# Linear attention with eight experts: outputs feature-major, denominators from scans of the key features

## The chip, the cores and the metric

The program runs on 8 cores of one Trainium2 chip. Each core takes half of one of the four sequences; nothing is exchanged between cores. The time is the device time in microseconds of the slowest core. A core has a matrix engine (PE, with its weight loads shown apart as PEld), a vector engine (DVE), a scalar engine (ACT), GpSimd (POOL) and a queue for transfers (SP). Each runs its own list of instructions in order; they meet in semaphores.

## The reference

Two branches read the layer-normalised input and are added to the input: a causal linear attention with 16 heads of 64, and a mixture of 8 experts, of which the best two count for each token.

```python
xn = layernorm(x)                                   # x: 4 x 1024 x 128
q, k, v = heads(xn @ wq.T), heads(xn @ wk.T), heads(xn @ wv.T)
phi(u) = exp(u @ omega.T - 0.5 * sum(u * u)) / sqrt(64)
kv_cumsum = cumsum(phi(k) outer v)                  # over the tokens
k_cumsum = cumsum(phi(k))
out = phi(q) @ kv_cumsum / (phi(q) . k_cumsum + 1e-6)
attention = out @ wo.T + bo
w = softmax of the top 2 of (xn @ Wr), spread over 8 experts
experts = sum_e w_e * ((silu(xn @ W1_e) * (xn @ W3_e)) @ W2_e)
result = x + attention + experts
```

## The kernel before

A core holds eight tiles of 128 tokens: four of its own, and four that come ahead of them (zeros where there are none). Products that need precision are made of three: each operand is split into a high and a low half, and high x high, low x high and high x low are added in PSUM. `three` (lines 1040 to 1043) issues them. PSUM has eight banks of 512 columns.

**First half.** For each of the eight tiles (steps 0 to 7) and each half of the heads (a unit) PE makes `raw` keys and the exponent argument, ScalarE squares, VectorE reduces the squares to norms (L815) and forms the argument (L825), ScalarE takes the exponential (L609). The same is done for the norms of the queries (L839). For the four tiles ahead GpSimd sums the features (L515) and PE multiplies them by the tokens; from these come the state before the core's own tiles (`prefix_state`) and, tile by tile, the running state (`add_to_state`, L1170), which ScalarE copies to SBUF in four pieces a tile (`take_state`, L637). PE turns the key features of the own tiles to feature-major (L1183), and VectorE copies them to `k_t` (`take_turn`, L834) in the step after. The banks 2 to 7 go round as a ring; a product waits until the one six places ahead of it has been read, by ScalarE or by VectorE. At the end of step 7 VectorE splits the query norms in two small operations (`split_q_norm`, L846 and L847).

From the routing weights on (L886) GpSimd splits w1, w3, wo and w2 into halves, a cast and a subtraction each (`split`, L456 and L458), while the steps 5 to 7 run. They are all inputs of later products.

**Second half.** The query features (L1116 to L1121, exponential L576) are made pair by pair. Then come eight pairs of heads, and beside them twelve blocks of 128 hidden units of the experts. For a pair, `scores` (L1274) multiplies key by query features for each of four tiles and two heads; VectorE masks them (L944); `outputs` multiplies query features by the running state (L1285) and masked scores by values (L1292), both token-major, with 65 columns a head, the 65th holding the sum of the key features, so that the denominator comes out beside the output. VectorE adds the constant, inverts and multiplies (`normalise`, L952 to L960). PE turns the result to feature-major (`turn_att`, L1308), and after a split (L726, L970) it goes through `output_projection`. A block of experts is `up` (two products of three, banks H and G), silu on ScalarE (L654), product on VectorE (L978), times the routing weight on GpSimd (L547), a split (L733, L985) and `down`. All lists are written out by hand in loops; the position of a call in the loop of each engine sets the order. The last pair isn't split; its part is made token-major with one product a tile (L1377) and added at the end to y, turned, and to the input (L1022, L1027).

## Time and profile before

| | us |
|---|---|
| three runs | 151.18, 152.79, 152.89 (median 152.79) |
| the profiled execution | 152.67 |
| its span on the slowest core (core 5) | 150.8 |
| spans of the eight cores | 147.9 to 150.8 |
| PE busy in the span | 139.5 (92%) |
| VectorE / ScalarE / GpSimd busy | 91.1 / 70.8 / 60.1 |

The profiled execution's own time is 1.87 us more than its span. Times in rows count from the start of the span. A row of the timeline has the start, how long the merged instructions took together, the engine, the line of the kernel, the operation, output and inputs by the program's names, the shape, and xN for N instructions in sequence; in brackets the idle time of the engine before it and who ended it. An f32 product of PE appears as two instructions; f32 products written with high and low halves appear as one. A matmul's end is modelled, so the start of the next row is the better measure of what it takes.

### The profile page before, as it was taken

The numbers are of one execution on the slowest core, as the hardware profiler recorded it, in microseconds if no ns is written. First come the engines' busy times: TensorE is split into PE (matmuls) and PEld (weight loads), VectorE is DVE, ScalarE is ACT, GpSimd is POOL, SyncE is SP. The second block draws the span as 40 slices with busy tenths as digits, with TensorE's granted clock in tenths as the row PEclk, the third lists the DMA queues.
The fourth block names the chain that finished last, engine by engine and source line by source line (L and its number), as shares of the span: only waits on it lengthen the run. The fifth ranks groups of instructions, "written<-read, shape, count | busy, mean of one in ns | idle before, by whom it ended". The sixth has DMA issues, their size and how long they took to land.

```text
span 150.8 us, 2555 instructions; the slowest of 8 cores (147.9 to 150.8 us)
## 1 busy us (share of the span) xinstructions
PE 139.5 (92%) x954; PEld 113.9 (76%) x954; DVE 91.1 (60%) x181; ACT 70.8 (47%) x132; POOL 60.1 (40%) x63
## 2 busy tenths in 40 slices
PE   6698899999999799997994999999999999999992
PEld 6576676477678688886873788879888797979881
DVE  1456989986585497785004457555484654757453
ACT  3044774786493987885635312124143231432110
POOL 6100389999910049999301220333222333213000
PEclk9999999999999999999999599999999999999999
DMA  4699991000000000013676840000000000000002
GB/s 96 176 211 328 322 289 52 2 0 0 2 0 4 0 2 4 4 20 55 131 179 125 185 126 23 0 0 0 0 4 0 0 2 0 4 0 2 0 0 70
DMA packets 9500, 9.13 MB, mean 61 GB/s; under 512 B 1136, under 2 KB 7952, under 8 KB 9488
## 3 DMA queue, kind: packets, MB, share of 16 engines
q1 hardware_dynamic: 9488, 8.97, 23.3%
q8 instruction: 7, 0.11, 0.3%
q14 instruction: 5, 0.04, 0.1%
HBM read 8.69 MB, written 0.28 MB: 59 GB/s over the span
## 4 chain that ended last, share of the span: by engine, by line
PE 72%; ACT 4%; DVE 3%; issue 1%; DVEq 0%; ACTq 0%
PE psum L1041 13%; PE psum L1043 12%; PE psum L1042 12%; PE psum L1292 9%; PE psum L1274 5%; PE psum L1285 5%; PE psum L1135 2%; PE psum L1308 2%; PE psum L1170 2%; PE psum L1183 2%; ACT state L637 1%; DVE xn L790 1%; PE psum L1121 1%; PE psum L1116 1%; PE psum L1118 1%; PE psum L1117 1%
## 5 line engine op out<-in xcount | busy, mean ns | idle before, releaser
L547 POOL TENSOR_TENSOR hid_w<-hid,expert_w 128x512 f32<-128x512 f32 x12 | 15.5, 1296 | 49.1 <-DVE hid L978 45.2
L978 DVE TENSOR_TENSOR hid<-psum,silu 128x512 f32<-128x512 f32 x12 | 8.3, 691 | 19.5 <-ACT silu L654 19.5
L733 ACT ACTIVATE hid_high<-hid_w 128x512 fp32r<-128x512 f32 x12 | 7.6, 632 | 23.8 <-POOL hid_w L547 23.8
L1292 PE MATMUL psum<-v_own,masked 128*128 128x65 f32 x128 | 15.2, 272 | 0.0
L1292 PEld LDWEIGHTS psum<-v_own,masked 128*128 128x128 f32 x128 | 14.9, 192 | 0.0
L654 ACT ACTIVATE silu<-psum 128x512 f32<-128x512 f32 x12 | 7.2, 597 | 16.4 <-PE psum L1043 16.4
L944 DVE TENSOR_TENSOR masked<-psum,causal 128x1024 f32<-128x1024 f32 x8 | 9.8, 1223 | 5.7 <-PE psum L1274 5.7
L1041 PE MATMUL psum<-x_high,w_high 128*128 128x512 f32 x24 | 10.3, 428 | 2.2 <-DVE hid L978 2.2
L825 DVE SCALAR_TENSOR_TENSOR arg<-half_norm,psum 128x512 f32<-128x512 f32 x16 | 10.9, 684 | 1.1
L609 ACT ACTIVATE phi<-arg 128x512 f32<-128x512 f32 x16 | 9.9, 626 | 3.2 <-DVE arg L825 3.2
L815 DVE TENSOR_REDUCE half_norm<-sq 128x8 f32<-128x512 f32 x16 | 10.8, 677 | 0.4 <-ACT sq L599 0.4
L599 ACT ACTIVATE sq<-psum 128x512 f32<-128x512 f32 x16 | 9.6, 597 | 2.6 <-PE psum L1043 2.0
L1274 PEld LDWEIGHTS psum<-q_t,k_t 64*128 64x128 f32 x128 | 8.4, 201 | 3.1 <-issue 2.8
L458 POOL TENSOR_TENSOR w_low<-w_raw,w_high 128x1536 fp32r<-128x1536 f32 x3 | 10.5, 3505 | 0.2
L515 POOL TENSOR_TENSOR phi_sum<-phi_sum,phi 128x512 f32<-128x512 f32 x8 | 10.2, 1292 | 0.4 <-ACT phi L609 0.4
L1274 PE MATMUL psum<-q_t,k_t 64*128 64x128 f32 x128 | 9.9, 298 | 0.0
L1043 PE MATMUL psum<-x_low,w_high 128*128 128x512 f32 x24 | 9.9, 412 | 0.0
L1042 PE MATMUL psum<-x_high,w_low 128*128 128x512 f32 x24 | 9.8, 407 | 0.0
L456 POOL CAST w_high<-w_raw 128x1536 fp32r<-128x1536 f32 x3 | 4.4, 1476 | 12.8 <-issue 12.8
L1285 PE MATMUL psum<-state,q_t 128*128 128x130 f32 x64 | 8.6, 277 | 0.0
L985 DVE TENSOR_TENSOR hid_low<-hid_w,hid_high 128x512 fp32r<-128x512 f32 x12 | 8.2, 682 | 0.4 <-ACT hid_high L733 0.4
L1041 PE MATMUL psum<-wk_high,x_high 128*128 128x512 f32 x16 | 7.5, 471 | 0.6 <-DVE wk_low L803 0.5
(164 smaller groups left out, 332.8 us busy)
## 6 DMA issues: line engine op xcount, KB each, us to landing
w_raw<-w SPq DMA_DIRECT2D x3, 768.0 KB, 10.2
expert_w<-gate_rows SPq DMA_DIRECT2D x8, 256.0 KB, 9.1
expert_w<-gate_rows SPq DMA_DIRECT2D x8, 128.0 KB, 9.3
wk_rows<-wk SPq DMA_DIRECT2D x2, 256.0 KB, 4.9
wq_rows<-wq SPq DMA_DIRECT2D x1, 512.0 KB, 7.8
wq_raw<-wq_t SPq DMA_DIRECT2D x2, 256.0 KB, 9.3
wv_full<-wv_t SPq DMA_DIRECT2D x2, 256.0 KB, 9.7
wo_raw<-wo_t SPq DMA_DIRECT2D x1, 448.0 KB, 12.7
```

The source lines that it names most:

```text
L458: nc.gpsimd.tensor_tensor(low_part[:, at], raw_part[:, at], high_part[:, at].bitcast(F32), ALU.subtract).then_inc(ready, 1)
L515: nc.gpsimd.tensor_tensor(phi_sum[:, at], phi_sum[:, at], phi[:, step % 2, at], ALU.add).then_inc(phi_summed, 1)
L547: nc.gpsimd.tensor_tensor(hid_w[:, n % 2, :], hid[:, n % 2, :], expert_w[:, n, :], ALU.mult).then_inc(weighted, 1)
L609: nc.scalar.activation(phi[:, step % 2, half * HALF:(half + 1) * HALF], arg[:, u % 2, :], ACT.Exp).then_inc(phi_ready, 1)
L815: nc.vector.tensor_reduce(half_norm[:, u % 2, :], sq[:, u % 2, :].rearrange("p (h d) -> p h d", d=HEAD), AX.X, ALU.add).then_inc(norm_read ...
L825: nc.vector.scalar_tensor_tensor(arg[:, u % 2, :].rearrange("p (h d) -> p h d", d=HEAD), half_norm[:, u % 2, :].unsqueeze(2).broadcast_to( ...
L1041: mm(dst, w_high, r_high, start=begin, stop=False, skip_group_check=not (begin and end))
L1042: mm(dst, w_low, r_high, start=False, stop=False, skip_group_check=not (begin and end))
L1043: return mm(dst, w_high, r_low, start=False, stop=end, skip_group_check=not (begin and end))
L1274: last = mm(psum[:, SCORES.start + h, at], k_t[of_head, pair, at], q_t[of_head, pair, at], start=True, stop=True)
L1285: mm(part, q_t[:, pair, t * P:(t + 1) * P], state[:, t, pair * PAIR_VAL:(pair + 1) * PAIR_VAL], start=(t % 2 == 0), stop=False, skip_group ...
L1292: last = mm(part[:, h * VAL:(h + 1) * VAL], masked[:, pair % 2, h, t, :], v, start=False, stop=True, skip_group_check=True)
```

## The change

The denominators no longer come out of the output products. The outputs are made feature-major at once, and each query feature is divided by its denominator before the scores.

- Values and state lose the 65th column. The state fits in one bank, and ScalarE copies it in one instruction. The sums of the key features ahead of the core's own tiles come from eight products (`prefix_z`) and a copy on VectorE (`take_z`).
- VectorE makes running sums of the key features along the tokens, by a scan for each pair and each half of the own tokens (`sum_keys`): four in step 6, four in step 7, eight after the last `take_turn`. Their inputs are `one`, a single element repeated, and `k_t`. It multiplies them by the query features (`times_query`).
- PE adds them up over each head into rows of the heads (`sum_queries`, 32-column weights), VectorE copies, PE turns, VectorE inverts and splits, PE turns back, ScalarE copies. `spread` multiplies the reciprocals by a pattern of heads (`head_rows`, made by GpSimd behind the splits) into a bank of 512 columns for each pair, and `scale_query` multiplies the query features by it.
- `outputs` uses the state and the values as weights of 64 columns, and query features and masked scores as moving data of 128 columns. `normalise` and `turn_att` are gone. The split of the output reads PSUM directly.
- The order of experts and pairs is new: experts 0 to 5 go up and 0 to 2 down before the loop of pairs; then one up a pair.

```diff
-            def take_state(tile, banks=state_bank):
...
-                    for h in range(2):
-                        of_head, vals = slice(h * HEAD, (h + 1) * HEAD), slice(h * VAL, (h + 1) * VAL)
-                        last = nc.scalar.activation(kept[of_head, :, vals], sums[of_head, :, :], ACT.Copy)
-                    last.then_inc(state_ready, 1)
+            def take_state(tile):
+
+                act.wait_ge(state_psum, tile - FIRST_OWN + 2)
+                nc.scalar.activation(state[:, state_after[tile], :], psum[:, STATE, :], ACT.Copy).then_inc(state_ready, 1)
...
+            def sum_keys(part, pair):
+
+                first_col, cols = part * SPAN // 2, slice(part * SPAN // 2, (part + 1) * SPAN // 2)
+                if part == 0:
+                    dve.wait_ge(z_ready, 1)
+                    dve.wait_ge(consts, V_CONSTS)
+                    initial = z_prefix[:, pair:pair + 1]
+                else:
+
+                    dve.wait_ge(summed_to[0], pair + 1)
+                    initial = k_sums[:, pair, first_col - 1:first_col]
+                dve.wait_ge(turn_ready, HALVES * (part + 1) * OWN // 2)
+                nc.vector.tensor_tensor_scan(out=k_sums[:, pair, cols], data0=one[:, 0:1].broadcast_to([P, SPAN // 2]),
+                                             data1=k_t[:, pair, cols], initial=initial, op0=ALU.mult,
+                                             op1=ALU.add).then_inc(summed_to[part], 1)
+
+            def times_query(pair):
+
+                dve.wait_ge(summed_to[1], pair + 1)
+                dve.wait_ge(q_ready, pair + 1)
+                nc.vector.tensor_tensor(k_sums[:, pair, :], k_sums[:, pair, :], q_t[:, pair, :], ALU.mult).then_inc(q_sums_ready, 1)
...
+        SUM_BEHIND = {6: range(0, PAIRS // 2), 7: range(PAIRS // 2, PAIRS)}
...
+                for pair in SUM_BEHIND.get(step, ()):
+                    sum_keys(0, pair)
...
-            def normalise(pair):
...
+            def invert():
+                high_part, low_part = per_head_parts[:, :, 0:HEADS], per_head_parts[:, :, HEADS:2 * HEADS]
+                dve.wait_ge(den_turned, 1)
+                then(nc.vector.tensor_scalar(den_by_token[:, :, :],
+                                             psum[:, DEN_TURNED, 0:P].rearrange("p (t h) -> p t h", h=GROUP)[:, :, 0:HEADS],
+                                             MARK * Z_EPS, None, ALU.add))
+                then(nc.vector.reciprocal(per_head[:, :, :], den_by_token[:, :, :]))
+                then(nc.vector.tensor_copy(high_part, per_head[:, :, :]))
+                nc.vector.tensor_tensor(low_part, per_head[:, :, :], high_part.bitcast(F32), ALU.subtract).then_inc(rec_split, 1)
+
+            def scale_query(pair):
+
+                dve.wait_ge(rec_psum, pair + 1)
+                dve.wait_ge(q_sums_ready, pair + 1)
+                nc.vector.tensor_tensor(q_t[:, pair, :], psum[:, REC, :], q_t[:, pair, :], ALU.mult).then_inc(q_scaled, 1)
...
+            for pair in range(PAIRS):
+                sum_keys(1, pair)
+                times_query(pair)
+                if pair >= PAIRS - 2:
+                    hidden(pair - PAIRS + 2)
+            hidden(2)
+            copy_den()
+            hid_lower(0)
+            invert()
+            hidden(3)
+            hid_lower(1)
+            scale_query(0)
+            hidden(4)
+            hid_lower(2)
+            mask(0)
...
+            def sum_queries():
+
+                from_ring([DEN])
+                pe.wait_ge(consts, DEN_CONSTS)
+                for pair in range(PAIRS):
+                    pe.wait_ge(q_sums_ready, pair + 1)
+                    first_col = 2 * (PAIRS - 1 - pair)
+                    for t in range(OWN):
+                        last = mm(psum[t * GROUP:(t + 1) * GROUP, DEN, 0:P], to_head[:, first_col:first_col + GROUP],
+                                  k_sums[:, pair, t * P:(t + 1) * P], start=(pair == 0), stop=(pair == PAIRS - 1),
+                                  skip_group_check=True)
...
+                def read_state(t, bank, start):
+                    tok = slice(t * P, (t + 1) * P)
+                    for h in range(2):
+                        rows = slice(h * HEAD, (h + 1) * HEAD)
+                        mm(psum[rows, bank, tok], state[rows, t, pair * HEAD:(pair + 1) * HEAD], q_t[rows, pair, tok],
+                           start=start, stop=False, skip_group_check=True)
+
+                def add_values(t, bank):
+                    tok = slice(t * P, (t + 1) * P)
+                    for h in range(2):
+                        rows = slice(h * HEAD, (h + 1) * HEAD)
+                        last = mm(psum[rows, bank, tok], v_own[:, t, (2 * pair + h) * HEAD:(2 * pair + h + 1) * HEAD],
+                                  masked[:, pair % 2, h, t, :], start=False, stop=True, skip_group_check=True)
...
+            up(1)
+            up(2)
+            sum_queries()
+            up(3)
+            turn_den()
+            down(0)
+            up(4)
+            turn_rec()
+            down(1)
+            spread(0)
+            down(2)
             scores(0)
+            spread(1)
+            up(5)
```

How it moves instructions, first on VectorE around the end of step 6 and step 7. Before:

```order
L834 COPY k_t<-psum 128x4x128 x2
L839 TENSOR_REDUCE q_norm<-sq_q 128x8
L815 TENSOR_REDUCE half_norm<-sq 128x8
L825 SCALAR_TENSOR_TENSOR arg<-half_norm,psum 128x512
L846 CAST q_norm_parts<-q_norm 128x4x16
L847 TENSOR_TENSOR q_norm_parts<-q_norm,q_norm_parts 128x4x16
L815 TENSOR_REDUCE half_norm<-sq 128x8
L825 SCALAR_TENSOR_TENSOR arg<-half_norm,psum 128x512
L834 COPY k_t<-psum 128x4x128 x4
L978 TENSOR_TENSOR hid<-psum,silu 128x512
```

In the changed kernel, where the scans are listed as scalar_tensor_tensor:

```order
L847 COPY k_t<-psum 128x4x128 x2
L878 SCALAR_TENSOR_TENSOR k_sums<-one,z_prefix,k_t 128x256 x4
L852 TENSOR_REDUCE per_head<-sq_q 128x8
L828 TENSOR_REDUCE half_norm<-sq 128x8
L838 SCALAR_TENSOR_TENSOR arg<-half_norm,psum 128x512
L859 CAST per_head_parts<-per_head 128x4x16
L860 TENSOR_TENSOR per_head_parts<-per_head,per_head_parts 128x4x16
L828 TENSOR_REDUCE half_norm<-sq 128x8
L838 SCALAR_TENSOR_TENSOR arg<-half_norm,psum 128x512
L847 COPY k_t<-psum 128x4x128 x2
L878 SCALAR_TENSOR_TENSOR k_sums<-one,z_prefix,k_t 128x256 x4
L847 COPY k_t<-psum 128x4x128 x2
```

Four scans now stand ahead of step 7's norms, and four between the copies of step 6's and step 7's features.

On PE, the end of one pair and the beginning of the next in the second half. Before, for a pair with two blocks of experts:

```order
L1274 MATMUL psum<-q_t,k_t 128x128 x8
L1041 MATMUL psum<-x_high,w_high 128x512
L1042 MATMUL psum<-x_high,w_low 128x512
L1043 MATMUL psum<-x_low,w_high 128x512
L1041 MATMUL psum<-x_high,w_high 128x512
L1042 MATMUL psum<-x_high,w_low 128x512
L1043 MATMUL psum<-x_low,w_high 128x512
L1308 MATMUL psum<-ident,att 128x128 x4
L1285 MATMUL psum<-state,q_t 128x130 x4
L1292 MATMUL psum<-v_own,masked 128x65 x8
```

In the changed kernel:

```order
L1321 MATMUL psum<-q_t,k_t 128x128 x8
L1357 MATMUL psum<-per_head_t,head_rows 128x512
L1374 MATMUL psum<-q_t,state 64x128 x8
L1381 MATMUL psum<-masked,v_own 64x128 x8
L1091 MATMUL psum<-x_high,w_high 128x512
L1092 MATMUL psum<-x_high,w_low 128x512
L1093 MATMUL psum<-x_low,w_high 128x512
```

The outputs stand directly behind the scores of the next pair, the turning is gone, and one product that spreads reciprocals has come in.

## Rows read from the trace of the kernel before

**Rows 1.** Head of the page, and its chain that ended last, by engine
```profile
span 150.8 us, 2555 instructions; the slowest of 8 cores (147.9 to 150.8 us)
...
PE 72%; ACT 4%; DVE 3%; issue 1%; DVEq 0%; ACTq 0%
```

**Rows 2.** Timeline of PE, from the first wait of the second half
```profile
82.15 0.50 PE L1041 MATMUL psum<-x_high,w_high 128*128 128x512 f32 x1 [2.23 <-DVE hid L978]
...
84.65 1.79 PE L1274 MATMUL psum<-q_t,k_t 64*128 64x128 f32 x16
```

**Rows 3.** Timeline of PE, one pair of heads
```profile
117.61 1.16 PE L1274 MATMUL psum<-q_t,k_t 64*128 64x128 f32 x16
118.70 0.50 PE L1041 MATMUL psum<-x_high,w_high 128*128 128x512 f32 x1
...
120.19 0.60 PE L1308 MATMUL psum<-ident,att 128*128 128x128 f32 x4
120.63 1.06 PE L1285 MATMUL psum<-state,q_t 128*128 128x130 f32 x8
121.52 1.90 PE L1292 MATMUL psum<-v_own,masked 128*128 128x65 f32 x16
123.23 0.48 PE L1041 MATMUL psum<-hid_high,w_high 128*128 128x512 f32 x1
...
126.84 1.16 PE L1274 MATMUL psum<-q_t,k_t 64*128 64x128 f32 x16
```

**Rows 4.** Timeline of DVE, from the end of step 6 through step 7
```profile
60.58 1.29 DVE L834 COPY k_t<-psum 128x512 f32<-128x512 f32 x2 [1.04 <-PE psum L1183]
62.34 0.69 DVE L839 TENSOR_REDUCE q_norm<-sq_q 128x8 f32<-128x512 f32 x1 [0.48 <-ACT sq_q L566]
...
64.41 0.49 DVE L846 CAST q_norm_parts<-q_norm 128x64 fp32r<-128x64 f32 x1
64.94 0.88 DVE L847 TENSOR_TENSOR q_norm_parts<-q_norm,q_norm_parts 128x64 fp32r<-128x64 f32 x1
...
66.50 0.69 DVE L825 SCALAR_TENSOR_TENSOR arg<-half_norm,psum 128x512 f32<-128x512 f32 x1
```

**Rows 5.** Timeline of POOL, the splits beside that
```profile
61.34 3.51 POOL L458 TENSOR_TENSOR w_low<-w_raw,w_high 128x1536 fp32r<-128x1536 f32 x1
64.79 0.94 POOL L456 CAST wo_high<-wo_raw 128x896 fp32r<-128x896 f32 x1
65.81 2.10 POOL L458 TENSOR_TENSOR wo_low<-wo_raw,wo_high 128x896 fp32r<-128x896 f32 x1
67.84 1.48 POOL L456 CAST w_high<-w_raw 128x1536 fp32r<-128x1536 f32 x1
```

**Rows 6.** Timelines of DVE and POOL around 23 us
```profile
22.56 1.07 DVE L790 TENSOR_SCALAR xn<-x_in_s,mv,rstd 128x128 f32<-128x128 f32 x1
23.55 1.30 DVE L790 TENSOR_SCALAR xn<-x_in_s,mv,rstd 128x128 f32<-128x128 f32 x1
...
22.24 3.76 POOL L515 TENSOR_TENSOR phi_sum<-phi_sum,phi 128x512 f32<-128x512 f32 x3
```

**Rows 7.** Timeline of ACT, PE and DVE, last features to first hidden block
```profile
66.80 1.59 ACT L637 ACTIVATE state<-psum 64x455 f32<-64x455 f32 x4 [0.38 <-PE psum L1170]
68.41 0.63 ACT L609 ACTIVATE phi<-arg 128x512 f32<-128x512 f32 x1
69.09 1.09 PE L1183 MATMUL psum<-ident,phi 128*128 128x128 f32 x8 [0.77 <-ACT phi L609]
...
81.40 0.69 DVE L978 TENSOR_TENSOR hid<-psum,silu 128x512 f32<-128x512 f32 x1 [10.33 <-ACT silu L654]
```

**Rows 8.** Groups by line and shape (mean ns); timeline of PE, state sums
```profile
L797 DVE TENSOR_TENSOR x_low<-psum,x_high 128x256 fp32r<-128x256 f32 x4 | 1.7, 416 | 0.7 <-ACT x_high L586 0.7
...
50.44 1.15 PE L1170 MATMUL psum<-v_own,phi 128*64 128x65 f32 x32 [0.93 <-ACT state L637]
```

**Rows 9.** Timeline of PE, the last turning of outputs
```profile
145.61 0.60 PE L1308 MATMUL psum<-ident,att 128*128 128x128 f32 x4
```

More of the change, by code:

```diff
@@ L296, in linear_attention_plus_moe @@
                     order.append(("fold", HALVES + half))
+                if step == PREFIX_STATE_STEP and half == 0:
+                    order.append(("z", 0))
             if step == GATE_STEP:
@@ L526, in _ @@
             sum_features(3)
-            for t in range(OWN):
-                constant(nc.gpsimd.memset(state[:, t, :], 0.0))
             pool.wait_ge(folded, 1)
@@ L1275, in scores @@
                 last.then_inc(score_psum, 1)
+            def sum_queries():
+                from_ring([DEN])
+                pe.wait_ge(consts, DEN_CONSTS)
+                for pair in range(PAIRS):
+                    pe.wait_ge(q_sums_ready, pair + 1)
[4 more added lines that the diff above has]
+                                  skip_group_check=True)
+                last.then_inc(den_psum, 1)
```

380 lines of the change are left out of this document (190 added, 190 removed).

## The prediction

> **What bounds the kernel now.** The page's head and its chain of waits come first [rows 1]: the span is 150.8 us, and PE alone carries 72% of the chain that ended last, so PE's own work and PE's own waits are what can be won or lost. This profiled execution took 152.67 us, 1.87 more than its span, and the median of the three runs is 152.79, so a span plus 1.9 can be set against the median. A difference below 2%, 3.06 us, cannot be told from none.
>
> The timeline of PE shows two kinds of stretch. From about 90 us on, one pair of heads takes 9.23 us without a gap (from 117.61 to 126.84) [rows 3]: scores 1.09, six full 512-column pieces 1.49, four turnings of the normalised outputs 0.44, reads of the running state 0.89, values 1.71, then fifteen pieces of 512 columns in 3.61 (about 0.228 each, and 0.1 at a change of kind). An f32 product appears as two pieces. The value products take 107 ns a piece for 65 columns, the scores 68 ns a piece for 128 columns: with 128-column weights the values pay for loading weights, not for columns. That is where the change saves. The other stretch is the handover before it. PE waits 2.23 us for the first hidden block, and the next six pieces take 2.50 instead of 1.49 and the scores 1.79 instead of 1.16 [rows 2, 3]: the clock granted on core 5 was at its lower level for part of that, 1.6 us lost.
>
> The third view decides the sum: VectorE and GpSimd side by side in step 7 of the first half. GpSimd splits weights back to back [rows 5]. VectorE casts 64 elements at 64.41 and needs 0.49 us, until GpSimd's subtraction (61.34 plus 3.51) has ended at 64.85. Its next operation, a subtraction of 64 elements with both inputs in SBUF, takes 0.88, until GpSimd's next cast has ended at 65.73 [rows 4, 5]. At 22.56 two VectorE operations of 128 elements follow each other and take 1.07 and 1.30 [rows 6]: each ended with one of the 1.25 us additions on GpSimd. So the two engines take turns: a VectorE operation with its inputs in SBUF waits out one whole GpSimd instruction, and the next one waits out the next.
>
> **The edits, and their price.**
>
> *Four scans in step 6.* After the copy of the turned features (60.58 plus 1.29, so 61.87) VectorE now does four scans of 256 elements. Both inputs, the one and the key features, lie in SBUF. The scan isn't in this trace. Below, it is an ordinary operation of 256 elements: 416 ns, 0.34 from start to start [rows 8]. Above, one of 512, such as the copies of key features: 0.69, or 0.60 [rows 4]. I take the lower, the row of its own size. The first scan waits for 64.85 and ends at 65.2. Then by turns: cast 0.94, scan, subtraction 2.10, scan, cast 1.48, scan: 65.2 + 4.52 + 3 x 0.34 = 70.7. The norms that began at 62.34 begin 8.4 us late. From there to the split is 2.07 [rows 4], 72.8. GpSimd has meanwhile begun its last subtraction, 3.5 long as at 61.34, so the cast of 64 elements waits for 74.2, and the subtraction behind it for GpSimd's new copy of head_rows, priced from the cast of 1536 columns as 1.48 x 1024/1536 = 0.99: 75.3. The last reduction and exponent argument take 1.37 more (65.82 to 67.19) and end at 76.7, where they ended at 67.19.
>
> *What that does to PE.* The turning of the last features began at 69.09, after an exponential that itself had waited for four state copies of 1.59 [rows 7]. These are now one copy of 0.6 (the 512-element rate of ScalarE here), long done, so 68.41 becomes 76.75 and 69.09 becomes 77.4. PE is 8.3 us late, and idle for most of it, because its banks are freed by the same VectorE. From that turning to the end of the first hidden block were 13.0 us (81.40 + 0.69 - 69.09) [rows 7]; no step between them is changed, so it ends at 90.4. VectorE itself is ready before: 76.7 + 1.2 (copy) + 1.4 (four scans) + 1.2 (copy) + 7 pairs at 1.05 (scan 0.42, a gap of 0.03, 0.60 for 512 elements) = 87.9. Call 90.4 U.
>
> *PE's work from U to the last value product.* The ten remaining expert pairs: 7 x 1.49 + 3 x 1.37 = 14.5; twelve down products 12 x 0.68 + 0.3 = 8.5; seven projections 4.8; eight scores 8.7; eight spreads of the reciprocals, one 512-column piece and a change of kind, 0.33 each, 2.6; five turnings at 0.11, 0.6. Outputs: 16 pieces for the state and 16 for the values, each for half of the array and 128 columns. The scores, which use half of its rows, show 68 ns; the state sums with 64-column weights show 36 for 65 columns (32 in 1.15) [rows 8], so 68 for 128 too. That is 2.18 a pair, 17.4 in all, against 2.60 + 0.44 a pair before. Denominators: 64 pieces of 32-column weights at the same 68 ns, 4.4; between 34 ns, if four run side by side, and 107. Together 61.5.
>
> *Waits inside it.* The denominators pass PE, VectorE, PE, VectorE, PE, ScalarE, PE, VectorE one after another, and the hidden blocks put between them fill only part of that. PE finishes the sums at U + 5.7 and expert 3 at U + 7.2; VectorE copies, then inverts in four small operations, two of which wait for GpSimd's 1.27 us product, until U + 8.5, and only then makes hidden 3 (U + 9.2), for which expert 4 has waited 1.1. Scaling of query 0, hidden 4 and the low half of hidden 2 stand in line on VectorE until U + 14.1, where PE has waited 2.1 for that half. Another 0.4 goes before the next scores and at smaller joints. From there VectorE has 4.7 us of work a pair against at least 6.4 of PE: no further wait. So 61.5 + 3.6 = 65.1.
>
> *Tail.* From the end of the last turning (145.61 plus 0.60) to the end of the span were 4.6 [rows 9]. The copy, last product, sum and store stay; the turning of y now starts earlier, which I put at 0.4: 4.2.
>
> *First half.* One state copy instead of four ends the wait of 0.93 before the state sums [rows 8]; the prefix sums of the features cost 16 pieces with 128-column weights, 1.7 at the 107 ns of the values, where 32 narrow ones were interleaved at about 0.03: 0.8 more. Bounds are a gain of 0.9 and a loss of 0.8; I take a gain of 0.2.
>
> *Clock.* The old kernel lost 1.6 us at the lower clock after 2.23 idle. The new one idles far longer. I take the same 1.6 once; none, or twice, are the bounds.
>
> Span: 90.4 + 65.1 + 4.2 - 0.2 + 1.6 = 161.1; with the 1.9 around it, **about 163.0 us**, 6.7% slower. Of that, 8.3 us are lost where the scans meet the splits, 7.6 on denominators, turnings and spreads, 3.3 in PE's waits (1.9 before U and 3.6 after it, against 2.2 before); the outputs win 6.9, turnings of the old kernel among them.
>
> **The page that would make it worse.** The trace has no recurrence, so only a rule speaks: the Trainium skill, "DVE: opcode table, instruction layouts, handler registers and perf-mode slots", section "Datapath and trigger behaviour", says that the built-in scan program runs at half throughput. No run so far shows it. The skill's "TensorEngine Tiling (Array Packing)", "Theoretical Speedup", allows 32-column weights four tiles side by side; the denominators would then be at the lower bound given above, 2.2 us less.
>
> **Rivals.** *The scan costs like 512 elements* (the first of those rules; 0.28). A sum that needs its predecessor may well be slower than a reduction; nothing here speaks against. Scans in step 6 then end at 71.8, the arguments at 77.8, VectorE gets to the first hidden block at 77.8 + 1.2 + 2.4 + 1.2 + 7 x 1.32 = 91.8, U is 92.5: 165.1.
> *The scans run in one go once the first is through* (0.10). Against it stands the pair at 22.56. Scans end at 66.3, the split waits for 1.48 and 2.10 in other places, U is 86.1: 158.7.
> *The scans don't wait for GpSimd at all* (0.20). One of their inputs is a single element repeated, unlike any operation of this trace. Four scans cost 1.4; the split, pushed on, then meets GpSimd's 2.10 subtraction; the last argument ends at 69.3, turning starts at 70.0, U is 83.0: span 152.1 without the clock's loss, 154.0 in all, no difference. This is also the way to the other side: the kernel is faster by 2% if, besides, the 320 half- and quarter-array pieces take less than 55 ns instead of 68 (4.3 us / 320 = 13 ns). That they are so fast has no row; the ideal of two side by side is about 54, half of 107.
> *The outputs don't get cheaper* would be the change not doing what it says: at 107 ns a piece they would add 10 us. The scores' rows speak against it; I count it within the loss.
>
> **Chances.** Forecast 0.42, scan at the 512 rate 0.28, one go 0.10, free port 0.20, of which 0.07 faster and 0.11 the same. So faster 0.07, same 0.11, slower 0.82. The range goes from 153.5, just under the free port, to 167.0, the slow scan with a second 1.6 of clock (166.7); about 0.12 lies below and 0.07 above.
>
> **What would show it.** In the new trace: four scans after the copy of step 5's features that end one by one with GpSimd's instructions, over 8 to 10 us; the last exponent argument near 77 and PE idle before it; 7 pairs of scan and product at 1.05 or at 1.3 us; output pieces at 68 ns; PE waiting about 1 and 2 us for hidden 3 and the low half of hidden 2; and a gapless loop of 6.4 to 7.1 us a pair. Wrong, if VectorE's scans take their bare 0.4 to 0.7 beside a busy GpSimd, or if VectorE becomes the bound of the loop.

## The result, and the profile after

The changed kernel takes **166.12 us** (median of 4 runs, 165.41 to 166.75), the kernel before 152.69 in the same session (4 runs, 151.18 to 152.89): 1.091 times as long, interval 1.081 to 1.101. The forecast was 163.0 with a range to 167.0. The direction and the place of the loss came out; two prices were wrong, that of a scan and that of the low clock.

Head of the page after, and its line of granted clock in 40 slices:

```profile
span 164.7 us, 2764 instructions; the slowest of 8 cores (159.9 to 164.7 us)
...
PE   6788999999989999127998696599999999999993
...
DVE  2569799865846969999999845435773755646533
...
PEclk9999999999999999965599689858999999999999
```

Against [rows 1] the span has grown by 13.9 us. PE's line has a hole ("12") in slices 17 and 18, where VectorE stands at 9, and after it the clock is at its lower level for part of eight slices. The page's chain gives PE 47% of the span where it was 72%, but that is no fall of PE's part: the chain is followed back only to 74.84 us here and sums to 54%, where it summed to 80% before.

Timeline of DVE after (core 4, the slowest), from the copy of step 5's features; it answers to [rows 4]:

```profile
59.58 1.29 DVE L847 COPY k_t<-psum 128x512 f32<-128x512 f32 x2 [1.04 <-PE psum L1228]
61.00 8.86 DVE L878 TENSOR_TENSOR_SCAN k_sums<-one,z_prefix,k_t 128x256 f32<-128x256 f32 x4
69.78 0.65 DVE L852 TENSOR_REDUCE per_head<-sq_q 128x8 f32<-128x512 f32 x1
...
71.73 1.41 DVE L859 CAST per_head_parts<-per_head 128x64 fp32r<-128x64 f32 x1
73.18 0.97 DVE L860 TENSOR_TENSOR per_head_parts<-per_head,per_head_parts 128x64 fp32r<-128x64 f32 x1
74.07 0.67 DVE L828 TENSOR_REDUCE half_norm<-sq 128x8 f32<-128x512 f32 x1
74.84 0.69 DVE L838 SCALAR_TENSOR_TENSOR arg<-half_norm,psum 128x512 f32<-128x512 f32 x1
75.44 1.28 DVE L847 COPY k_t<-psum 128x512 f32<-128x512 f32 x2
76.64 2.67 DVE L878 TENSOR_TENSOR_SCAN k_sums<-one,z_prefix,k_t 128x256 f32<-128x256 f32 x4
...
80.59 0.75 DVE L878 TENSOR_TENSOR_SCAN k_sums<-one,k_sums,k_t 128x256 f32<-128x256 f32 x1
81.38 0.69 DVE L886 TENSOR_TENSOR k_sums<-k_sums,q_t 128x512 f32<-128x512 f32 x1
...
91.30 0.69 DVE L1025 TENSOR_TENSOR hid<-psum,silu 128x512 f32<-128x512 f32 x1 [0.91 <-ACT silu L663]
```

And POOL beside the first four scans; it answers to [rows 5]:

```profile
60.31 3.52 POOL L477 TENSOR_TENSOR w_low<-w_raw,w_high 128x1536 fp32r<-128x1536 f32 x1
63.77 1.32 POOL L475 CAST wo_high<-wo_raw 128x896 fp32r<-128x896 f32 x1
65.18 2.33 POOL L477 TENSOR_TENSOR wo_low<-wo_raw,wo_high 128x896 fp32r<-128x896 f32 x1
67.46 1.86 POOL L475 CAST w_high<-w_raw 128x1536 fp32r<-128x1536 f32 x1
```

Four scans span 8.86 us: the last ends at 69.86, half a microsecond behind the cast that ends at 69.32. The wait goes both ways: the cast of 896 columns takes 1.32 here and 0.94 in [rows 5], that of 1536 columns 1.86 and 1.48. The same four scans, once GpSimd is through, take 2.67. A bare scan of 256 elements takes 0.73 to 0.75, and 0.64 to 0.66 from one to the next; a pair of scan and product takes 1.39.

Timeline of PE after: its waits, the sums over heads, and one pair of the loop without a gap; it answers to [rows 2, 3, 7]:

```profile
71.86 1.12 PE L1228 MATMUL psum<-ident,phi 128*128 128x128 f32 x4 [5.41 <-DVE arg L838]
...
76.24 1.97 PE L1228 MATMUL psum<-ident,phi 128*128 128x128 f32 x8 [0.93 <-ACT phi L631]
...
92.05 0.74 PE L1091 MATMUL psum<-x_high,w_high 128*128 128x512 f32 x1 [1.86 <-DVE hid L1025]
...
94.85 2.27 PE L1332 MATMUL psum<-k_sums,to_head 128*32 128x128 f32 x64
...
100.81 0.50 PE L1091 MATMUL psum<-x_high,w_high 128*128 128x512 f32 x1 [1.30 <-DVE hid L1025]
...
106.14 0.80 PE L1091 MATMUL psum<-hid_high,w_high 128*128 128x512 f32 x1 [1.98 <-DVE hid_low L1032]
...
119.37 1.16 PE L1321 MATMUL psum<-q_t,k_t 64*128 64x128 f32 x16
120.47 0.50 PE L1357 MATMUL psum<-per_head_t,head_rows 128*128 128x512 f32 x1
120.90 1.09 PE L1374 MATMUL psum<-q_t,state 64*64 64x128 f32 x16
121.92 1.09 PE L1381 MATMUL psum<-masked,v_own 128*64 128x128 f32 x16
122.94 0.50 PE L1091 MATMUL psum<-x_high,w_high 128*128 128x512 f32 x1
```

The outputs of one pair take 2.04 us (120.90 to 122.94), 64 ns a piece, where before the reads, values and turnings of [rows 3] took 3.04.

**How the runs below are compared.** Cores start over 2 us apart, in both kernels (VectorE's first exponent argument begins between 14.3 and 16.6 us). So each run is read from one event, VectorE's copy of step 5's key features (60.58 in [rows 4], 59.58 here), to the first hidden block and from there to the end of the span. These are medians over the eight cores; "idle" is PE's in the 60 us from the copy.

| kernel | copy to first hidden | from there to the end | sum | PE idle |
|---|---|---|---|---|
| before | 20.83 | 69.25 (67.9 where the clock stayed up) | 90.05 (88.7) | 3.0 |
| after | 30.83 (31.72 and 31.99 on cores 4 and 2) | 70.9 | 101.75 (100.1 to 105.1) | 13.0 |
| e1, repeated one in PSUM | 24.96 | 72.1 | 97.1 | 9.7 |
| e2, TensorE kept at work | 30.79 | 69.4 | 100.2 | 3.8, the rest filled |
| e3, all scans late | 27.94 | 72.65 | 100.65 | 13.15 |
| e4, no denominators | 20.00 | 63.5 | 83.5 | 5.5 |
| e5, e1 and kept at work | 24.96 | 69.4 | 94.4 | 3.9, the rest filled |
| x2, reordered | 20.06 | 72.3 | 92.4 | 6.75 |
| x3, x2 with the one in SBUF | 26.0 | 72.3 | 98.35 | 9.6 |
| x4, experts early | 20.07 | 72.5 | 92.6 | 5.7 |
| x5, x4 in step | 20.06 | 67.7 | 87.8 | 2.3 |

### The profile page after: what moved, and what is told of

It reads as the page before. It is cut to its first block, busy times and chain, and to the rows that moved or that the text cites. A ratio compares the mean times of both kernels' runs of the same rounds, so it can differ in the third digit from the quotient of the medians.

```text
span 164.7 us, 2764 instructions; the slowest of 8 cores (159.9 to 164.7 us)
## 1 busy us (share of the span) xinstructions
PE 144.4 (88%) x1047; PEld 110.2 (67%) x1047; DVE 113.0 (69%) x194; ACT 67.3 (41%) x121; POOL 57.3 (35%) x64
## 4 chain that ended last, share of the span: by engine, by line
PE 47%; DVE 4%; ACT 2%; issue 1%; DVEq 0%
PE psum L1091 8%; PE psum L1092 6%; PE psum L1093 6%; PE psum L1321 6%; PE psum L1381 5%; PE psum L1374 5%; PE psum L1357 2%; PE psum L1166 1%; PE psum L1171 1%; PE psum L1167 1%; PE psum L1168 1%; PE psum L1332 1%; DVE hid L1025 1%; PE psum L1228 1%; ACT L663 1%
## 5 line engine op out<-in xcount | busy, mean ns | idle before, releaser
L569 POOL TENSOR_TENSOR hid_w<-hid,expert_w 128x512 f32<-128x512 f32 x12 | 15.9, 1325 | 64.3 <-DVE hid L1025 42.4
L1091 PE MATMUL psum<-x_high,w_high 128*128 128x512 f32 x24 | 11.5, 478 | 3.2 <-DVE hid L1025 3.2
L663 ACT ACTIVATE silu<-psum 128x512 f32<-128x512 f32 x12 | 7.0, 595 | 16.7 <-PE psum L1093 16.7
L878 DVE TENSOR_TENSOR_SCAN k_sums<-one,z_prefix,k_t 128x256 f32<-128x256 f32 x8 | 11.5, 1500 | 0.1
L1228 PE MATMUL psum<-ident,phi 128*128 128x128 f32 x32 | 5.9, 337 | 6.3 <-DVE arg L838 5.4
L536 POOL TENSOR_TENSOR phi_sum<-phi_sum,phi 128x512 f32<-128x512 f32 x8 | 10.1, 1282 | 1.7 <-ACT phi L631 1.6
L1092 PE MATMUL psum<-x_high,w_low 128*128 128x512 f32 x24 | 10.4, 435 | 0.0
L1228 PEld LDWEIGHTS psum<-ident,phi 128*128 128x128 f32 x32 | 4.4, 171 | 7.3 <-DVE arg L838 5.7
L1091 PEld LDWEIGHTS psum<-x_high,w_high 128*128 128x128 f32 x24 | 5.0, 207 | 6.2 <-DVE hid L1025 4.0
L734 ACT ACTIVATE att_high<-psum 128x512 fp32r<-128x512 f32 x7 | 4.2, 599 | 11.6 <-PE psum L1381 11.6
```

What stands on the lines that cost most here:

```text
L536: nc.gpsimd.tensor_tensor(phi_sum[:, at], phi_sum[:, at], phi[:, step % 2, at], ALU.add).then_inc(phi_summed, 1)
L569: nc.gpsimd.tensor_tensor(hid_w[:, n % 2, :], hid[:, n % 2, :], expert_w[:, n, :], ALU.mult).then_inc(weighted, 1)
L878: nc.vector.tensor_tensor_scan(out=k_sums[:, pair, cols], data0=one[:, 0:1].broadcast_to([P, SPAN // 2]), data1=k_t[:, pair, cols], initia ...
L1091: mm(dst, w_high, r_high, start=begin, stop=False, skip_group_check=not (begin and end))
L1092: mm(dst, w_low, r_high, start=False, stop=False, skip_group_check=not (begin and end))
L1228: last = nc.tensor.transpose(bank[:, i * P:(i + 1) * P], phi[:, step % 2, pair * P:(pair + 1) * P], ident[:, :])
```

## The experiments

The kernel before had a median between 151.9 and 152.6 us in the sessions of all of them; ratios are to it.

**e1: the repeated one read from PSUM.** Theory A is that a scan with both inputs in SBUF takes turns with GpSimd; theory B that a scan is slow in that place by itself.

```diff
+                then(nc.vector.tensor_copy(psum[:, 1, 0:1], one[:, :]))
...
-                nc.vector.tensor_tensor_scan(out=k_sums[:, pair, cols], data0=one[:, 0:1].broadcast_to([P, SPAN // 2]),
+                nc.vector.tensor_tensor_scan(out=k_sums[:, pair, cols], data0=(psum[:, 1, 0:1] if part == 0 else one[:, 0:1]).broadcast_to([P, SPAN // 2]),
```

> The repeated element of the eight first-half scans is read from a PSUM bank instead of SBUF, so these scans have one input in SBUF and one in PSUM; a 128x1 copy puts it there. Theory A (a VectorE operation with both inputs in SBUF waits out a GpSimd instruction): the four scans of step 6 take 0.75 us each like the later ones of the changed kernel (3.0 us instead of 8.86), the two small operations of the split still wait, and the time falls to 157 to 161 us. Rival B (the scans are slow in that place by themselves, for instance beside PE or the transfers): they keep about 2.2 us each and the time stays at 166.

Measured: 160.96 us (160.54 to 161.91), ratio 1.061 (1.055 to 1.067), 5.2 us less than the changed kernel. Timelines of DVE and POOL on core 2, in step 6:

```profile
62.83 1.29 DVE L847 COPY k_t<-psum 128x512 f32<-128x512 f32 x2 [1.04 <-PE psum L1230]
64.25 2.67 DVE L880 TENSOR_TENSOR_SCAN k_sums<-psum,z_prefix,k_t 128x256 f32<-128x256 f32 x4
...
68.79 1.42 DVE L859 CAST per_head_parts<-per_head 128x64 fp32r<-128x64 f32 x1
...
63.59 3.51 POOL L477 TENSOR_TENSOR w_low<-w_raw,w_high 128x1536 fp32r<-128x1536 f32 x1
67.04 0.94 POOL L475 CAST wo_high<-wo_raw 128x896 fp32r<-128x896 f32 x1
```

The scans lie wholly inside GpSimd's subtraction and neither engine delays the other: 2.67 and 3.51, their bare times. The cast behind them, both sides in SBUF, still waits (1.42 for 64 elements). The first hidden block comes 5.87 us earlier. A is shown; most of the 8.86 us were waits on GpSimd, and one input in PSUM removes them. The scan's bare price did not move: 0.64 to 0.67 us from one to the next with the one in PSUM too.

**e3: all sixteen scans behind the last copy of features.**

```diff
-        SUM_BEHIND = {6: range(0, PAIRS // 2), 7: range(PAIRS // 2, PAIRS)}
+        SUM_BEHIND = {}
...
             for pair in range(PAIRS):
+                sum_keys(0, pair)
                 sum_keys(1, pair)
```

> All sixteen scans stand behind the last copy of turned features, each pair's two scans together; nothing else is changed. Theory A (the price lies in the meeting with the splits): step 7 is on time again (last exponent argument near 66 instead of 75.5), only two or three scans meet GpSimd's last two instructions, VectorE is ready for the first hidden block near 88 because eight scans of 0.66 are now serial there, and the time is 158 to 162. Rival B (the sixteen scans cost the same wherever they stand): 166.

Measured: 164.71 us (164.14 to 165.88), ratio 1.086 (1.079 to 1.093). Timeline of DVE on core 7, and PE's wait:

```profile
68.54 0.69 DVE L838 SCALAR_TENSOR_TENSOR arg<-half_norm,psum 128x512 f32<-128x512 f32 x1
69.55 2.60 DVE L847 COPY k_t<-psum 128x512 f32<-128x512 f32 x4 [0.32 <-PE psum L1229]
72.06 3.44 DVE L878 TENSOR_TENSOR_SCAN k_sums<-one,z_prefix,k_t 128x256 f32<-128x256 f32 x1
75.54 1.34 DVE L878 TENSOR_TENSOR_SCAN k_sums<-one,k_sums,k_t 128x256 f32<-128x256 f32 x1
...
91.31 0.80 PE L1092 MATMUL psum<-x_high,w_high 128*128 128x512 f32 x1 [9.78 <-DVE hid L1025]
```

The last argument ends 6.6 us after the copy, as before the change, instead of 15.95. Yet only 2.9 us reach the first hidden block and 1.4 the time: the first scan waits out GpSimd's last subtraction (71.44 to 74.96), the second its copy of head rows, and in all fourteen scans and seven products stand ahead of the hidden block. PE's idle time is the same 13 us, 9.8 of it in one place. The expected 158 to 162 was too low since I still counted VectorE as having slack; from here on VectorE's own work is what bounds the stretch.

**e2: TensorE kept at work.** Products of the identity, read by nobody, stand ahead of the pieces that wait.

```diff
+            def fill(bank, products):
+                for _ in range(products):
+                    mm(psum[:, bank, 0:P], ident[:, :], ident[:, :], start=True, stop=True)
...
+            fill(REC, 8)
             up(2)
```

> Products of no use are put into PE's idle time: 24 and 3 and 4 ahead of turnings in step 7, 8 ahead of expert 2, 5 ahead of expert 4, 8 ahead of down 2, each 0.21 us at the full clock, 11 us in all against 13 us of idle time. Theory A (PE's lower clock after each long idle time costs 6 to 7 us of the changed kernel's 166): the granted clock stays at 1.0 through these places and the time falls to 159 to 162. Rival B (the low clock is not from idleness): the clock still drops and the time stays at 166 or rises by up to 2, as far as the fillers overrun the idle time.

Measured: 163.57 us (162.96 to 164.57), ratio 1.076 (1.069 to 1.082): 2.5 us less than the changed kernel, not the 4 to 7 expected. Its line of granted clock (the 6 stands at 8 us, far ahead of this), and for the changed kernel, on core 4, windows (PE, PEld, DVE, ACT, POOL busy, granted clock, DMA share, GB/s) and two rows of ACT:

```profile
PEclk9969999999999999999999999999999999999999
...
76.00:80.00 4.00, 3.76 (x13) 3.38 (x14) 4.00 (x8) 0.71 (x3) 0.00 (x0) 0.50 0.56 144
...
92.00:96.00 4.00, 3.95 (x38) 2.88 (x42) 3.25 (x4) 1.23 (x2) 2.57 (x2) 0.57 0.02 6
...
108.00:112.00 4.00, 4.00 (x21) 3.32 (x22) 1.82 (x2) 0.00 (x0) 0.00 (x0) 0.50 0.00 0
...
81.66 0.60 ACT L598 ACTIVATE q_t<-psum 128x512 f32<-128x512 f32 x1 [1.11 <-PE psum L1171]
...
90.67 1.08 ACT L663 ACTIVATE silu<-psum 128x512 f32<-128x512 f32 x2
```

On core 4 of the changed kernel the granted clock is at its lower level after each of PE's three longest idle times (5.41, 1.86 and 1.98 us). Every core has the first of these low stretches, and what it costs depends on how far it reaches. On six cores it ends 19.4 to 20.5 us after the copy; VectorE is the later one there, and the first hidden block comes 30.7 to 30.9 us after the copy, against 30.8 at the full clock. On cores 4 and 2 it ends 22.3 and 22.8 us after the copy. PE's query projections are later, ScalarE waits for them (81.66) and reaches its first silu at 90.67, and VectorE waits 0.91 and 1.13 us for it: 31.72 and 31.99 us to the hidden block. Behind the block the clock costs 1.5 us in the median (70.9 against 69.4), nothing on cores 0 and 3, where it stays up (69.4), and 4.0 on core 4, the slowest. Core 4's sum is 105.1 against 100.2 on every core here, 4.9 for the clock in all. I had counted all low stretches as time.

**e4: no denominators.** Scans, products with the queries, sums over heads, reciprocals, spreads and scalings are left out; outputs come unnormalised in the new form.

```diff
-        SUM_BEHIND = {6: range(0, PAIRS // 2), 7: range(PAIRS // 2, PAIRS)}
+        SUM_BEHIND = {}
...
-                sum_keys(1, pair)
-                times_query(pair)
...
-            sum_queries()
-            turn_den()
-            turn_rec()
-            spread(0)
```

> Leaves out all denominators: no scans, no products of sums and queries, no sums on PE, no inversion, no spreads, no scaling; outputs stay feature-major and unnormalised. It prices the output form alone. Expected from the rows: outputs 2.04 us a pair against 3.04, no turning stage, step 7 on time, PE's work from the first hidden block about 54 us: 143 to 147 us, 4 to 6% under the kernel before. If it comes out at 150 or more, the feature-major outputs themselves don't pay and the loss is not the denominators' alone.

Measured: 148.69 us (147.62 to 149.47), ratio 0.978 (0.970 to 0.986), above the 143 to 147 expected: with less of its own work PE waits more, 5.5 us. The new form of the outputs, with the new order of experts and with the clock up on both sides, is worth 5.2 us (88.7 to 83.5). All the rest is the price of the denominators:

| part | us | from |
|---|---|---|
| outputs, turnings, copies in the new form | -5.2 | e4 against before |
| scans taking turns with GpSimd | +5.9 | after against e1 |
| VectorE's other work ahead of the first hidden block | +5.0 | e1 against e4, 24.96 and 20.00 |
| PE's sums, spreads, turnings and the waits between them | +5.9 | e2 against e4, 69.4 and 63.5 |
| clock, median core | +1.5 | after against e2 |
| sum | +13.1 | 101.75 less 88.7 is 13.05 |

**e5: the two cures together.** The one in PSUM, and products that nobody reads (14, 5 and 8) ahead of up(2), up(4) and down(2) alone, where the idle time costs.

```diff
+            fill(REC, 14)
             up(2)
...
+            fill(REC, 5)
             up(4)
...
+            fill(DEN_TURNED, 8)
             down(2)
```

> The one in PSUM for the first half of the scans, and TensorE kept at work with products that nobody reads ahead of up(2) (14), up(4) (5) and down(2) (8). Theory A (the two costs add: alternation with GpSimd 5.9 us to the first hidden value, clock 1.5 to 3 us behind it): from the copy of step 5's key features to the first hidden value 25.0 us, from there 69.4 us, total 94.4 us; time 157 to 159.5 us, against 160.96 with the one in PSUM alone. Theory B (the clock falls where no filling stands, in the shortened wait for the first hidden value): total 96 to 97 us, time 160 to 161 us.

Measured: 159.12 us (157.94 to 162.18), ratio 1.045 (1.036 to 1.053); to the first hidden block 24.96, then 69.4, sum 94.4 in the median. All three are the numbers of theory A: the two costs are separate and add.

**x2: the change in another order.** It looks for what is left once nothing waits for the scans. The core of the diff:

```diff
-        SUM_BEHIND = {6: range(0, PAIRS // 2), 7: range(PAIRS // 2, PAIRS)}
+        EARLY = PAIRS - 2
+        SUM_BEHIND = {7: range(EARLY)}
...
-        UPS = [[6], [7], [8], [9], [10], [11], [], []]
-        DOWNS = [[3, 4], [5, 6], [7], [8], [9], [10], [11], []]
+        UPS = [[9], [10], [11], [], [], [], [], []]
+        DOWNS = [[6, 7], [8], [9], [10], [11], [], [], []]
...
             for pair in range(PAIRS):
                 sum_keys(1, pair)
                 times_query(pair)
-                if pair >= PAIRS - 2:
-                    hidden(pair - PAIRS + 2)
+                if pair >= 3:
+                    hidden(pair - 3)
+                if pair >= 4:
+                    hid_lower(pair - 4)
```

> The change written in another order, to see whether feature-major outputs and scanned denominators are worth having once nothing waits for them. The first scans stand behind the last argument of step 6's unit (as in the run with the scans late, VectorE alone), the repeated one is read from PSUM for them (as in the run with the one in PSUM), pairs 6 and 7 are scanned in one 512-column instruction each, expert hidden(0) to hidden(4) and their lower parts stand between the scans, up(0) to up(8) have banks and places ahead of the spreads, the sums over heads come in two parts. Theory A (the change's cost is where it was put, the gain of its outputs is 5.3 us as the run without denominators showed): from the copy of step 5's key features to the end 83 to 87 us, where the kernel before has 88.7 to 90.3 and the changed kernel 100 to 105; time 146 to 151 us. Theory B (the scans themselves are too long for VectorE, 16 x 0.66 us or more whatever stands between them): PE idles for the hidden values as before, total 90 to 95 us, time 152 to 158 us.

Measured: 155.82 us (154.25 to 156.62), ratio 1.021 (1.016 to 1.027). The first hidden block is on time (20.06). The total of 92.4 is theory B's, though not by its words: hidden blocks come every 2.9 to 4.2 us, one behind each pair's scan and product, and PE, which needs 2.2 us for an expert's ups and down, idles 5.8 us for them on core 1. Adding up PE's work shows why my 83 to 87 could not be reached: 78.0 in e4 without its idle time, plus 6.7 for the denominators' own products, is 84.7, against 85.7 before. **The new form saves PE about one microsecond in all, at most.** (x5, below, bears this out.)

**x3: x2 with the one in SBUF again** (e1's edit undone).

> The reordered kernel with one thing undone: the six early scans read the repeated one from SBUF again. Theory A (scans with both inputs in SBUF take turns with GpSimd, whatever their place): the scans that run beside GpSimd's split of w2 and its copies of head rows go at GpSimd's pace, 3 to 5 us later to the first hidden value than in x2_reordered, and the time 3 to 5 us above it. Theory B (GpSimd has nearly finished there, and other work hides the rest): within 1.5 us of x2_reordered.

Measured: 161.52 us (160.94 to 161.94), ratio 1.060 (1.055 to 1.065), 5.7 us above x2 with 3 to 5 expected. Timeline of DVE for the six early scans, of x3 (69.75) and of x2 (67.69):

```profile
69.75 8.31 DVE L891 TENSOR_TENSOR_SCAN k_sums<-one,z_prefix,k_t 128x256 f32<-128x256 f32 x6
```

```profile
67.69 3.95 DVE L893 TENSOR_TENSOR_SCAN k_sums<-psum,z_prefix,k_t 128x256 f32<-128x256 f32 x6
```

The waits on GpSimd show again, in another place and another order: 4.4 us more for six scans, 5.9 more to the first hidden block.

**x4: all ups and ten downs ahead of the outputs,** two hidden blocks between scans, and the later scans with a one in PSUM bank 7.

```diff
-            return OUT if n in (1, 3, 5, 7) else (H, G)
+            return (SCORES.start, SCORES.start + 1) if n == 2 else OUT if n in (1, 4, 6, 8, 10) else (H, G)
...
-        DOWNS = [[6, 7], [8], [9], [10], [11], [], [], []]
+        DOWNS = [[10], [11], [], [], [], [], [], []]
...
+                dve.wait_ge(*left(last_in_bank(REC)))
+                then(nc.vector.tensor_copy(psum[:, REC, 0:1], one[:, :]))
```

> x2_reordered with the order taken further. All twelve experts' ups and ten downs stand ahead of the outputs (in x2_reordered nine ups and six downs), so that VectorE has two hidden blocks between two pairs' scans; up(2) gets the banks of the scores as a third pair of banks; the scans of pairs 4 to 7 read a one that lies in PSUM bank 7. TensorE's work from the copy of step 5's key features on is counted from the runs: without denominators 83.5 us less 5.5 idle = 78.0, and 6.7 for sums, spreads and turnings, 84.7 us; before it is 88.7 less 3.0 idle = 85.7 us. So the form can win about 1 us of TensorE's time at most, and only if TensorE idles no longer than before. Theory A (the 5.8 us idle of x2_reordered are VectorE's supply of hidden blocks, and go with more experts between the scans): idle 2 to 3 us, total from the copy 87 to 89 us, time 150 to 152.5 us. Theory B (each hidden block still waits for the longest of scans, GpSimd's weighting and ScalarE's chain; the idle moves to the outputs' loop, which has lost its experts): idle 5 us or more, total 91 to 93 us, time 154 to 156.5 us.

Measured: 155.92 us (155.29 to 157.96), ratio 1.024 (1.015 to 1.032), total 92.6: theory B's numbers. But the trace names places, not a limit. Timeline of PE on core 2, its waits:

```profile
86.45 0.47 PE L1127 MATMUL psum<-hid_high,w_high 128*128 128x512 f32 x1 [1.78 <-issue]
...
106.88 0.50 PE L1127 MATMUL psum<-hid_high,w_high 128*128 128x512 f32 x1 [1.38 <-DVE hid_low L1046]
...
111.46 0.50 PE L1127 MATMUL psum<-hid_high,w_high 128*128 128x512 f32 x1 [2.10 <-DVE hid_low L1046]
```

Each is a down product that waits for a lower part, and the lower part stands in VectorE's queue behind an instruction that waits for something else: behind pair 5's product and a hidden block, then behind the first scaling of queries, which waited 1.81 us for PE's spread, then behind the first mask.

**x5: x4 with the queues in step.**

```diff
-            sum_keys(1, 5)
-            times_query(5)
             hidden(2)
             hid_lower(0)
             hidden(3)
             hid_lower(1)
+            sum_keys(1, 5)
+            times_query(5)
...
+            hid_lower(8)
             scale_query(0)
             hidden(11)
+            hid_lower(9)
+            hid_lower(10)
             mask(0)
...
             up(11)
+            spread(0)
             down(7)
-            spread(0)
```

> x4_early_experts with the queues brought in step. Its trace shows TensorE idle for 0.5, 1.8, 1.4 and 2.1 us on core 2: VectorE times the fifth pair's sums with the queries ahead of the first lower part, and stands 1.8 us at the first scaling of the queries (for a spread that TensorE reaches behind down(7)) with a lower part queued behind it. Here the lower part of block 0 goes ahead of the fifth pair's scan, spread(0) ahead of down(7), the lower parts of blocks 8 to 10 ahead of the masks, and down(10) ahead of the outputs. Theory A (only the order in the queues is at fault): idle in 60 us from the copy 1.5 to 3 us, total from the copy 87 to 89.5 us against 92.6, time 149.5 to 152.5 us, a ratio of 0.98 to 1.00. Theory B (VectorE, ScalarE and GpSimd each take their turn with a block and one step or other of the chain stays late): idle 4 us or more, total 91 us or more, time 154 to 156 us.

Measured: **151.23 us** (6 runs, 149.35 to 152.50), ratio **0.989** (0.981 to 0.996): 9% below the changed kernel, and 1.1% below the one before. The interval lies below 1, but 1.1% is less than the 2% from which a difference is counted here, so its time counts as the same as before the change. Total 87.8 on all eight cores, PE idle for 2.3 us. Head, clock line, and DVE's whole scan beside a GpSimd at work:

```profile
span 149.0 us, 2763 instructions; the slowest of 8 cores (146.9 to 149.0 us)
...
PEclk9999999999999999999999999999999999999999
...
91.28 1.27 DVE L879 TENSOR_TENSOR_SCAN k_sums<-psum,z_prefix,k_t 128x512 f32<-128x512 f32 x1
```

Form and order together are worth 88.7 less 87.8, 0.9 us, with the clock up. Over that stretch PE is busy for 81.9 us here (core 1), 82.6 in the kernel before (core 2, clock up) and 75.1 in e4 (core 0): the denominators' products cost 6.8, and 0.7 is left. The other 1.4 us on five of eight cores is the clock, which the kernel before loses behind its wait of 2.23 us [rows 2] and this one keeps. Not shown is how much of both the old form would gain from the same treatment: the kernel before with its experts in this order, or with products that nobody reads in that wait, was not run.

**e6: one prefix product instead of eight.**

```diff
-                for pair in range(PAIRS):
+                for pair in range(1):
```

> The changed kernel with one product of TensorE for the prefix sums of the key features instead of eight (the first pair's sum stands for all eight, so the denominators are others). Theory A (the eight products with one column each, 16 pieces in 1.95 us, are what makes the steps from the fifth to the seventh slower than before, 20.57 against 20.18 us between the arguments of units 8 and 12, and what goes before the clock's fall to 0.53 on one core): 1.7 us of pieces go, the distance is 18.9 to 19.6 us, on no core above 19.8 us. Theory B (VectorE sets the pace there): 20.2 us or more, and a core with a fall of the clock there may still appear. The time as a whole 164 to 166 us.

Measured: 165.27 us (one run). Between the arguments of units 8 and 12 lie 19.0 us on every core (18.99 to 19.04), theory A; before it is 20.16 to 20.21, after 20.57 (21.66 on core 0). Fourteen pieces less are worth 1.55 us, so the sixteen cost about 1.8, and the rest of the edit (one state copy for four, the old interleaved sums gone) wins 1.4.

## Why the prediction was right, and where it was not

*The meeting of scans and splits* [rows 4 to 6]. Right, in mechanism and nearly in size: scans ended 10.1 us after the copy by the forecast and 10.3 measured; the last argument 16.1 and 15.95; the last turning 16.8 and 16.7. e1 and x3 show the mechanism by taking it away and putting it back. The free port, a rival at 0.20, and the scans in one go, at 0.10, fall.

*The price of a scan* was mis-sized. I took 0.34 us for 256 elements, from the row of an ordinary operation of that size [rows 8]; it is 0.64 to 0.66 from start to start and 0.75 bare, and 1.27 bare for 512 elements, where a copy has 0.69 [rows 4]. A recurrence is no ordinary operation, and this trace had no row for one, so the lower bound was no better founded than the upper one. In step 6 the error was hidden by the waits on GpSimd. Behind them it was not: seven pairs at 1.39 instead of 1.05 and four scans in 2.67 instead of 1.4 made VectorE, not PE's chain, set the first hidden block. It ends 31.4 us after the copy (core 3) instead of 29.8, near the rival's 31.9. That rival, held at 0.28, had the scan's price right, and its 165.1 lies nearer to the 166.12 than the forecast. The Trainium skill, "DVE: opcode table, instruction layouts, handler registers and perf-mode slots", section "Datapath and trigger behaviour", says that the built-in scan program runs at half throughput. The trace agrees: 0.64 to 0.66 us for the 0.34 of an ordinary operation of 256 elements, and 1.27 for the 0.69 of a copy of 512.

*PE's work and waits from there to the last value product.* Forecast 65.1, measured 64.3 on core 3 of the changed kernel, where no low clock falls into it. The terms inside were off, and that they nearly cancel is luck: sums over heads 2.0 instead of 4.4, outputs 2.04 a pair instead of 2.18, a spread 0.43 instead of 0.33, and about 2 us more at joints of kinds of product. The sums take 32 ns a piece at the full clock, half of my 68, near the lower bound of 34. The Trainium skill, "TensorEngine Tiling (Array Packing)", section "Theoretical Speedup", gives a tiling factor of four, up to four times the speed, where a dimension is at most 32. The trace agrees within that: 32 ns where a whole-array piece of 128 columns takes 110 (a turning, 0.44 us for four [rows 3]). The waits were forecast as 1.1 for hidden 3 and 2.1 for the low half of hidden 2; they are 1.30 and 1.98.

*Tail.* 4.2 forecast, 4.3 measured.

*First half.* Forecast a gain of 0.2, measured a loss of 0.4: e6 splits it into a gain of 1.4 and a cost of 1.8. The pieces cost what I gave them (1.7); what the old interleaved sums and state copies had cost I put at 0.9 for each, 1.8 in all, and that was 0.4 too much. The sign of a small difference of two terms was not to be had from these rows.

*Clock.* Forecast 1.6 once. It is 1.5 on the median core but 4.9 on the slowest, and the time is the slowest core's. This is the largest of the terms by which 163.0 fell 3 us short: from the forecast span of 161.1 to 164.7, +1.6 for the first hidden block without the clock's part, -0.8 for PE's work and waits, +0.1 tail, +3.3 clock, and -0.8 ahead of the copy, where core 4 began 1.6 earlier than the core of [rows 4] and was then 0.6 slower (-0.2 was forecast): 3.4 against 3.6. "None, or twice, are the bounds" was too narrow for a kernel with six idle times of 0.9 us or more behind the copy instead of one.

*The outputs.* Against 6.9 forecast for the pairs and turnings alone, e4 gives 5.2 for the whole kernel, since with less work PE waits more (5.5 us idle). "The outputs don't get cheaper" falls.

*A sum that does not close.* The breakdown that ends the forecast (8.3 lost at the meeting, 7.6 on new products, 3.3 in waits, 6.9 won), with the 0.2 of the first half and the 0.4 of the tail, gives 11.7 us, and the forecast span is only 10.3 above the old one. The piece prices are too low: for the kernel before they give 14.5 + 8.5 + 4.8 + 8.7, and 8 x 3.04 for outputs, 60.8 us, where it takes 62.5 without the low clock (82.09 to 146.21 [rows 7, 9], less 1.6). Most of the 2 us at joints, with some smaller waits, could have been seen there.

What stays open: why the clock falls on some cores and not on others at the same idle time; the runs show only that in the second half it follows idle time and that useless products keep it up.

## What to carry to other kernels

Before an operation goes into a stretch where VectorE and GpSimd are both busy, look where its inputs lie: with both in SBUF the scans here paid for whole instructions of the other engine, with one in PSUM nothing, and one column copied there was enough. A scan took nearly twice an ordinary operation; work moved from TensorE to VectorE must be counted on VectorE's queue up to the next thing TensorE waits for, and here the saving on TensorE (7.7 us) was nearly all taken by the products that the new form needs (6.7 to 6.8). Where a reordering seems to gain nothing, list the idle times with the instruction that each stands behind: x4 and x5 hold the same work, and 4.7 us lie between them.

## What the hardware showed that was not expected

- **One-column products cost like 65-column ones, and a low clock can follow them.** Sixteen pieces with 128 x 128 weights and one column each take 1.95 us, 112 ns from one to the next, where 65 columns took 107 [rows 3]. And on some cores the granted clock falls to its lower level right behind them, without PE having been idle. Windows of core 0 of the changed kernel, the pieces at 46.22 to 48.02:

```profile
46.00:48.00 2.00, 2.00 (x26) 1.93 (x23) 1.11 (x2) 0.00 (x0) 0.00 (x0) 1.00 0.04 8
48.00:50.00 2.00, 2.00 (x8) 1.57 (x8) 0.05 (x1) 0.60 (x1) 0.00 (x0) 0.61 0.00 0
50.00:52.00 2.00, 2.00 (x7) 1.58 (x6) 1.40 (x3) 1.40 (x3) 0.00 (x0) 0.53 0.00 0
```

  A core with this takes 1.1 us longer between units 8 and 12 (21.7 against 20.57). It is so on 18 of the 80 cores of the ten profiled kernels with the sixteen pieces, and on none of the 16 of the kernel before and e6. With e6 as one run that is suggestive, not shown.
- **GpSimd waits for VectorE as VectorE waits for it:** its cast of 896 columns took 0.94 us alone and 1.32 with a scan ahead of it.
- **A low clock costs only what another engine does not hide:** the low stretch of 10 to 14 us ahead of the first hidden block moved that block by about 0.1 us or less on the six cores where it ended by 20.5 us after the copy, and by 0.9 to 1.2 us on the two where it ended about 2 us later.
